# Decoder layer with top-4 experts: the second half's gate products in two parts of two batches, with an expert's first products between them

## The edit

The gate products of the second half are issued in two parts: batches 4 and 5 stay after `expert` of product 13, batches 6 and 7 move behind `hidden` of product 16. Each part waits for its own low part of x2: the first for `x2T_split` 3, the second for 4. Only the second part counts `gate_done`. The first half's gate products keep their place and their wait.

```diff
-            def gate_rows(n):
+            def gate_rows(n, first, count):
+
                 pe.wait_ge(wg_lo_ready, 1)
-                pe.wait_ge(x2T_split, 2 * n + 2)
-                for q in range(HB):
+                pe.wait_ge(x2T_split, 2 * n + (first + count) // 2)
+                for q in range(first, first + count):
                     tokens = slice((HB * n + q) * S, (HB * n + q + 1) * S)
...
                     last = whole(1, False, True)
-                last.then_inc(gate_done, 1)
+                if first + count == HB:
+                    last.then_inc(gate_done, 1)
...
-            gate_rows(0)
+            gate_rows(0, 0, HB)
...
             for e in range(2, E + 2):
-                hidden_and_expert(1, e)
+                hidden(1 + (e + AHEAD) // E, (e + AHEAD) % E)
+                if e == 6:
+                    gate_rows(1, 2, 2)
+                expert(1 + e // E, e % E)
                 if e == 2:
                     turn_x2(1)
                 if e == 5:
-                    gate_rows(1)
+                    gate_rows(1, 0, 2)
```

## The computation

```python
gate = xt @ wg                                   # xt: x2, 1024 x 256; wg: 256 x 8
top_val, top_idx = jax.lax.top_k(gate, 4)
gs = jax.nn.softmax(top_val, axis=-1)
gs_eff = jnp.ones_like(gs) + gs - jax.lax.stop_gradient(gs)
h = jax.nn.relu(jnp.einsum('nd,ehd->neh', xt, w1))
out_all = jnp.einsum('neh,eoh->neo', h, w2)
out = jnp.einsum('nk,nko->no', gs_eff, take(out_all, top_idx))
x = _layernorm(x + out)
```

## Baseline

| | before |
|---|---|
| median of 3 runs | 193.83 us (193.74 to 196.78) |
| profiled execution | 193.83 us, span 191.6 us, granted clock 0.993 |
| PE (TensorE) busy | 179.9 us, 94% of the span |
| DVE (VectorE) busy | 151.8 us, 79% |
| POOL (GpSimd) busy | 123.7 us, 65% |
| ACT (ScalarE) busy | 109.9 us, 57% |
| chain that ended last | PE 62%, DVE 19%, issue 6%, ACT 4%, POOL 3% |

### Its profile

How to read it: one execution, slowest core, us unless ns; L and a number is a source line. 1 busy time by engine, 2 the same in 40 slices (tenths; PEclk the granted TensorE clock), 3 DMA queues, 4 the chain that set the end, 5 groups by cost and what they waited for, 6 DMA issues and landing times.

```text
span 191.6 us, 4282 instructions
## 1 busy us (share of the span) xinstructions
PE 179.9 (94%) x1298; PEld 137.7 (72%) x1298; DVE 151.8 (79%) x356; ACT 109.9 (57%) x443; POOL 123.7 (65%) x183
## 2 busy tenths in 40 slices
PE   7798999999999999899999999899999999999960
PEld 6656677777777777566666665457999999989950
DVE  0463758688888888995899999999799965997883
ACT  3269889998989897853242000045345782645530
POOL 2034353649494949698879999897545567647540
PEclk9999999999999999999999999999999999999997
DMA  4699910310000003211133333310000000101011
GB/s 120 196 333 377 372 39 5 104 34 5 0 2 3 0 5 111 109 32 55 54 88 102 87 107 87 108 56 0 0 3 0 0 7 0 56 0 46 12 55 55
DMA packets 10900, 13.53 MB, mean 71 GB/s; under 512 B 1536, under 2 KB 9856, under 8 KB 10496
## 3 DMA queue, kind: packets, MB, share of 16 engines
q1 hardware_dynamic: 10224, 13.02, 20.9%
q10 hardware_dynamic: 656, 0.27, 0.5%
HBM read 12.24 MB, written 1.05 MB: 69 GB/s over the span
## 4 chain that ended last, share of the span: by engine, by line
PE 62%; DVE 19%; issue 6%; ACT 4%; POOL 3%; DVEq 2%; DMA 2%; ACTq 0%; POOLq 0%
PE bank L1094 8%; PE bank L1102 7%; PE bank L1067 7%; DVE z L779 6%; PE bank L1282 6%; PE bank L1284 5%; PE bank L1283 5%; PE bank L1158 5%; DVE vT L788 5%; PE bank L1116 4%; PE bank L1137 3%; PE bank L1078 3%; ACT probs L278 2%; DMA bqk_sb<-in_bqk 2%; PE bank L1159 2%
## 5 line engine op out<-in xcount | busy, mean ns | idle before, releaser
L278 ACT ACTIVATE probs<-bank,bound 128x128 f32<-128x128 f32 x128 | 45.6, 384 | 6.7 <-DVE bound L722 6.1
L1158 PE MATMUL bank<-kv,toep_sb 128*128 128x512 f32 x64 | 33.0, 598 | 0.8 <-DVE z L779 0.8
L493 POOL TENSOR_TENSOR kv<-vT,ctx_c 128x512 f32<-128x512 f32 (+1 forms) x32 | 33.4, 1070 | 0.0
L607 POOL TENSOR_TENSOR hT_lo<-probs,hT_hi 128x256 fp32r<-128x256 f32 x32 | 23.8, 753 | 14.4 <-ACT hT_hi L399 7.6
L447 POOL TENSOR_TENSOR kM<-kT,const_sb 128x512 f32<-128x512 f32 x15 | 15.8, 1052 | 25.5 <-ACT kT L270 25.5
L722 DVE TENSOR_REDUCE bound<-bank 128x4 f32<-128x512 f32 x32 | 20.6, 686 | 13.6 <-PE bank L1094 13.6
L278 ACT ACTIVATION_READ_ACCUMULATOR probs<-bank,bound 128x1 f32 x128 | 28.6, 223 | 0.0
L966 DVE SCALAR_TENSOR_TENSOR x_sb<-bank,weight,x_sb 128x256 f32<-128x256 f32 x58 | 24.4, 477 | 4.3 <-PE bank L1284 4.3
L1159 PEld LDWEIGHTS bank<-kv,toep_sb 128*128 128x128 f32 x64 | 12.2, 190 | 15.3 <-issue 15.3
L399 ACT ACTIVATE probs<-bank 128x256 f32<-128x256 f32 x32 | 12.2, 381 | 18.0 <-PE bank L1284 18.0
L779 DVE TENSOR_TENSOR z<-bank,ctx_c 128x512 f32<-128x512 f32 x32 | 21.2, 684 | 1.3 <-PE bank L1159 0.3
(11 more groups left out here) (121 smaller groups left out, 416.3 us busy)
## 6 DMA issues: line engine op xcount, KB each, us to landing
toep_sb<-in_toep SPq DMA_DIRECT2D x32, 128.0 KB, 2.0
ffn_sb<-in_ffnT SPq DMA_DIRECT2D x2, 1024.0 KB, 9.0
xT_sb<-in_xT SPq DMA_DIRECT2D x8, 128.0 KB, 5.6
x_sb<-in_x SPq DMA_DIRECT2D x1, 1024.0 KB, 7.5
ctx_r<-in_ctx_rows SPq DMA_DIRECT2D x1, 1024.0 KB, 9.6
ctx_c<-in_ctx_cols SPq DMA_DIRECT2D x1, 1024.0 KB, 12.3
out<-x SPq DMA_DIRECT2D x7, 128.0 KB, 1.7
w_sb<-in_WT SPq DMA_DIRECT2D x2, 256.0 KB, 4.0
```

Of the source, the lines that this page charges most:

```text
L278: ins = nc.scalar.activation(probs[:, c, t, r * S:(r + 1) * S], ps_heads[c][t][:, r * S:(r + 1) * S], ACT.Exp, bias=bound[:, c, t, r:r + 1 ...
L493: nc.gpsimd.tensor_tensor(kv[:, slot].rearrange("p (m j i) -> p m j i", i=CH, j=CH), at(vT).unsqueeze(2).to_broadcast(shape), at(ctx_c).un ...
L1158: mm(ps_conv[slot][:], near, kv[:, slot], start=True, stop=False)
```

## A guess before measuring

TensorE was taken as the bound: 0.53 us won at the gates, expected given back at product 16, where GpSimd's chain comes 0.18 us later; likeliest 0.1 us lost, so 193.9 us, between 193.3 and 194.4.

## Measured

About level: a run takes 0.4% less time than it did.

| | before | after |
|---|---|---|
| median of 20 runs each | 194.34 us (193.62 to 196.78) | 193.56 us (193.25 to 193.69) |
| ratio | | 0.996, 95% interval 0.9948 to 0.9972 |
| profiled execution | 193.83 us, span 191.6 us | 193.25 us, span 191.2 us |

The medians are 0.78 us apart, more than the two profiled executions. The kernel before has two groups of runs: ten of 193.62 to 194.10 us (median 193.98) and nine of 194.59 to 194.91 us, and a single run of 196.78 us; the kernel after has one group. The time saved is thus 0.42 us against the lower group, and the rest is that the upper group is gone. A later profile of the kernel before with such a longer time (194.77 us, in the experiments) shows TensorE's clock at half for 3.4 us; that the nine runs here are of this kind is taken from their times, since their clocks are not on record.

The account below looks back on a forecast made before the run.

Parts of the forecast that it names:

- its lower end: Fast end of the range, 193.3 us: 0.5 us saved if GpSimd's low part of product 16 comes early.
- The stop ahead of the gates is gone: Ahead of the second half's gate products: TensorE no longer waits for the second low part of x2, 0.53 us ahead.
- GpSimd's low part of product 16 gives it back: At product 16's second products: GpSimd's chain behind the gates moves 0.18 us back, to 163.88; TensorE, there at 163.17, waits.
- Behind it nothing changes: After product 16's second products: nothing changes, so the sum is between 0.5 us saved and 0.2 us lost.
- The rival, VectorE's rank steps stretching that low part: At GpSimd's low part of product 16: VectorE's nearer rank steps stretch it another 0.3 us, about 194.3 us; no separate chance.
- the slower end: Slow side of the range, up to 194.4 us; its strongest way was the stretched low part, for about 194.3 us.

## Afterwards

### Why the prediction was wrong

The prediction was 193.9 us, 0.1 us slower than a time before of 193.83, within 193.3 to 194.4. Measured were 193.56 us against 194.34, 0.4% faster by the ratio. The main cause is that TensorE no longer stops ahead of the second half's gate products. With the two parts each waiting for its own low part, but nothing between them, the kernel took 193.45 us; with the order of the change, but the old wait, it took 194.30 us, no better than before. Among the runs at the full clock the wait alone is worth 0.55 us in the old order and 0.71 us in the new one, and the order alone costs 0.1 to 0.3 us. About half of the 0.78 us lies between runs at the full clock (193.56 against 193.98 us); the other half is, by the times of the runs, a fall of TensorE's clock that no longer comes. That 193.56 us lies within the range is luck: its lower end stood for GpSimd's low part of product 16 coming early, and that part came later than said.

- **The stop ahead of the gates is gone, and gives 0.53 us there: right.** The gates start at 157.82 us instead of 158.35, and their end moves only 0.09 us back (0.18 was said), with the first products of product 16 done. Each part of the gates took 0.81 us, where 0.89 was said.
- **GpSimd's low part of product 16 gives it back: right, and worse than said.** TensorE begins that product's second products at 164.01 us; 163.88 was said, and 163.70 was the time before. GpSimd begins that low part 0.53 us later: 0.09 come from the later end of the gates and 0.43 from two of its small operations, which VectorE's rank steps held up. With that low part moved ahead of the gates' work on GpSimd, the kernel took 192.95 us.
- **"Behind it nothing changes": the step that failed.** Before, TensorE had a second stop at 170.56 us, worth 0.69 us, which the prediction did not count. It hung on VectorE: ScalarE's logarithm waited 2.08 us for VectorE's variance of pair 1, and the relu of product 21, which TensorE needed, stood behind the logarithm. After the change the logarithm comes 0.86 us earlier and the stop is gone. Two things bring it forward. Without the stop at the gates, VectorE begins its sums of product 14 0.52 us earlier, and 0.56 us earlier with the two parts in a row. With the new order, its rank step takes 0.43 us instead of 0.85 beside GpSimd; it takes 0.42 us with the order and the old wait, and 0.84 us with the two parts in a row, where the second stop stays. In the kernel before, with only the logarithm put one product later, the runs at the full clock fell from 194.0 to 193.27 us, so that stop is real and was there to be won. By the traces the whole change loses 0.34 us up to product 16 and wins 0.69 us at product 23. The loss would have been taken up by the second stop in any case; the 0.35 us that are left come from the earlier logarithm.
- **The time before was taken from three runs and one profile: also missed.** 193.83 us belongs to one of two kinds of runs. In 27 of 61 further runs of the kernel before, the mean clock and the time (about 194.8 us) are those of a fall of TensorE's clock; the profile of one such run shows 1.2 GHz from about 161.5 us on, for 3.4 us. It follows the stop and the sixteen narrow gate matmuls behind it. After the change it came in none of 20 runs; with the stop put back alone, in 4 of 12. The stop was priced at its 0.53 us, without the fall of the clock that follows it in some runs.
- **The rival, VectorE's rank steps stretching that low part:** they did stretch GpSimd, by 0.43 us ahead of the low part, but the slower end did not follow, since VectorE's own steps came earlier and with them the logarithm.

Not settled: what exactly brings the clock down. Sixteen narrow matmuls without the stop (0 of 7 runs) and the stop with eight of them (0 of 12) did not; the stop with sixteen did in some runs, in a row or in two parts. Other stops of TensorE, such as 0.9 us at 164 us after the change, were not followed by a fall. Kernels with stops of other lengths were not tried.

### What to carry to other kernels

Follow each engine's queue to its next meeting with the bound engine: work that moves one engine also moves the others, and a wait in a strict order (a logarithm ahead of a relu) can be worth more than the wait that the change is about. Where several parts of an operand come one by one, wait for each part by itself; here that alone gave all of the gain (193.45 us with it alone, 193.56 us with the reordering as well), and the reordering took at one place about what it gave at another. Before a change of half a microsecond is priced, look at the spread of the runs: two groups are a mechanism, and a profile shows only one of them.

### What the hardware showed

- A stop of TensorE of only 0.5 us, with the sixteen narrow gate matmuls behind it, was followed in 27 of 61 runs by a fall of the clock. In a profile of such a run TensorE is at 1.2 GHz for 3.4 us, beginning 2.9 us after the stop ends, in the midst of dense matmuls; in a second profile, of the kernel before with only the logarithm put one product later, it is so for 3.4 us, beginning 2.4 us after the stop. In the other runs the same stop and matmuls were not followed by it.
- VectorE and GpSimd hold each other up even in the smallest operations: GpSimd's product of two numbers a partition took 0.44 us instead of 0.19 beside a 0.41 us step of VectorE on two operands, and ended 0.05 us behind it.
